# Group normalisation statistics moved to ScalarE, convolution bands over four slots, channel means in other PSUM banks

**Profiler page.** The page is one execution under the profiler, slowest core; times in us unless marked ns, Lnnn a source line. Parts: engine busy times, 40 slices in busy tenths (PEclk is TensorE's granted clock), DMA queues, the critical chain, the costliest instruction groups (busy, mean ns, idle before and its releaser), DMA issues. The chain is left out here.

```text
span 2440.7 us, 38536 instructions
## 1 busy us (share of the span) xinstructions
PE 2067.9 (85%) x11748; PEld 1344.8 (55%) x11748; DVE 1738.6 (71%) x3185; ACT 1311.8 (54%) x1706; POOL 1479.3 (61%) x1187
## 2 busy tenths in 40 slices
PE   3022468999998999999999999999869999999984
PEld 2000345666665666666666676666537666666642
DVE  2399877667888667888765655654325678999988
ACT  0021234566665466665666666655412577777784
POOL 0253455677786577876765555544334688888952
PEclk9999678999999899999999999999855799999998
DMA  1554532123232122221111111111021112333335
GB/s 51 122 144 110 142 96 54 36 78 97 80 97 74 39 69 75 70 71 51 52 52 44 44 47 50 36 30 30 17 80 41 34 35 73 97 103 95 97 97 175
DMA packets 122978, 175.98 MB, mean 72 GB/s; under 512 B 26774, under 2 KB 122523, under 8 KB 122779
## 3 DMA queue, kind: packets, MB, share of 16 engines
q1 hardware_dynamic: 122778, 173.53, 25.9%
HBM read 116.24 MB, written 57.19 MB: 71 GB/s over the span
## 5 line engine op out<-in xcount | busy, mean ns | idle before, releaser
L962 DVE SCALAR_TENSOR_TENSOR cv<-pad,taps,cv 128x448 f32<-128x448 f32 x448 | 343.7, 802 | 1.7
L1214 PE MATMUL hid_ps<-mid_y,up 98*128 98x448 f32 x672 | 289.1, 567 | 20.0 <-DVE mid_y L1005 17.7
L745 POOL TENSOR_TENSOR root<-var,consts 112x4 f32<-112x4 f32 x112 | 137.4, 1227 | 231.4 <-DVE var L1024 231.4
L1313 PE MATMUL yz_ps<-h,down 128*97 128x448 f32 x672 | 274.8, 545 | 0.0
L749 POOL TENSOR_TENSOR lo<-sq,hi 97x448 bf16<-97x448 f32 x112 | 115.8, 1034 | 172.4 <-ACT hi L829 172.4
L1103 PEld LDWEIGHTS x_ps<-consts,root 112*97 112x97 f32 x1344 | 168.3, 167 | 90.1 <-issue 63.3
L1537 DVE TENSOR_REDUCE g_top<-g_pre_ps 128x1 f32<-128x1344 f32 x105 | 163.5, 1557 | 67.9 <-PE g_pre_ps L1565 67.9
L818 ACT ACTIVATE h<-hid_ps 128x1344 f32<-128x1344 f32 x112 | 144.6, 1291 | 118.0 <-PE hid_ps L1214 117.3
L861 ACT ACTIVATE sq<-x 97x448 f32<-97x448 f32 x112 | 64.6, 577 | 265.7 <-DVE x L1070 265.7
L1103 PE MATMUL x_ps<-consts,root 112*97 112x112 f32 x1344 | 194.0, 267 | 13.7 <-POOL root L763 9.4
L1444 POOL TENSOR_SCALAR g_h_cut<-g_h 128x448 f32<-128x448 f32 x105 | 144.7, 1378 | 97.7 <-ACT g_h L1485 95.1
(11 more groups left out here) (244 smaller groups left out, 5511.4 us busy)
## 6 DMA issues: line engine op xcount, KB each, us to landing
sx<-in_x SPq DMA_DIRECT2D x336, 56.0 KB, 1.9
xb<-in_x SPq DMA_DIRECT2D x112, 168.0 KB, 3.5
xc<-conv_stream SPq DMA_DIRECT2D x112, 168.0 KB
xin<-in_x SPq DMA_DIRECT2D x112, 168.0 KB
ffn_stream<-x SPq DMA_DIRECT2D x105, 168.0 KB
g_x<-ffn_stream SPq DMA_DIRECT2D x105, 168.0 KB
g_xf<-ffn_stream SPq DMA_DIRECT2D x105, 168.0 KB, 2.6
out<-g_o SPq DMA_DIRECT2D x105, 168.0 KB, 2.5
```

The source lines that it names most:

```text
L745: tt(root3[:, :], var3[:, :], half, ALU.pow).then_inc(n3_pw, 1)
L962: ins = stt(o, src, taps[:, k, at_:at_ + 1], o, ALU.mult, ALU.add)
L1214: last = mm(hid_ps[:, m, 0:T], up[:, 128 * m:128 * m + 128], y2[0:CX, :], start=True, stop=True)
L1313: last = mm(y_ps[0:CM, 0:T], down[:, m, :], h[:, m, :], start=(m == 0), stop=(m == HB - 1))
```

**Old kernel.**

| What | us |
|---|---|
| median of 3 runs | 2439.37 |
| the profiled execution, its own time | 2442.63 |
| its span | 2440.7 |
| TensorE busy (matmul) | 2067.9 |
| VectorE busy | 1738.6 |
| GpSimd busy | 1479.3 |
| ScalarE busy | 1311.8 |
| a start of the gelu to the next, slots without convolution (1314.5 to 1326.1) | 11.6 |
| three starts of the gelu around the group step of block 3 | 779.4, 797.8, 817.7 |
| first start of the gelu | 350.2 |
| one squaring pass of ScalarE, 97x448 | 0.577 |
| one read of its accumulator | 0.187 |

**Computes.**

```python
def _gn(v, G=32, eps=1e-05):
    g = v.reshape(B_, G, C_ // G, H_, W_)
    m = jnp.mean(g, axis=(2, 3, 4), keepdims=True)
    s = jnp.var(g, axis=(2, 3, 4), keepdims=True)
    return ((g - m) / jnp.sqrt(s + eps)).reshape(v.shape)

# first block, on _gn(x)
s0, s1, s2 = jnp.split(x, NS, axis=1)
s1 = _dwconv(s1 + s0, dw_w0, dw_b0)
s2 = _dwconv(s2 + s1, dw_w1, dw_b1)
x = jnp.concatenate([s0, s1, s2], axis=1)
# then LN over channels, qkv, attention over channels, proj, LN, MLP with gelu

# the whole
x = x + _L0_conv_ref(_gn(x), ...)
t = _to_tokens(x)
t = t + _L1_attn_ref(_ln_t(t), ...)
t = t + _L1_ffn_ref(_ln_t(t), ...)
```

**Change tried.** The statistics become two ScalarE passes over each tile, `Identity` and `Square`, each with a sum accumulated on the way; VectorE sums these over the tiles and divides by the count. A band now takes four slots, in which each convolution does 3, 2, 2 and 2 taps, so that the bands of one block follow those of the block before without a gap. `FIRST_CONV` goes from 40 to 47, so the whole convolution starts 7 slots earlier and blocks follow every 28 slots as before; `CONV1` and `CSUM` shift with it. The mean matmuls write to banks 0 and 1 of `hid_ps` after the down product, instead of to `sm_ps` before it. The group steps come in two places of VectorE's slot, and the rings `s0` and `u` have one buffer less.

```diff
-    SXR, XBR, S0R, UR, CR, MR = 3, 2, 4, 3, 2, 2
+    SXR, XBR, S0R, UR, CR, MR = 3, 2, 3, 2, 2, 2
-    FIRST_CONV = 40
+    FIRST_CONV = 47
-        stats = sb(ctx, "stats", [128, 3, TILES, 6])
+        stats = sb(ctx, "stats", [128, 3, TILES, 2])
+        sx_out = sb(ctx, "sx_out", [128, 2, T])
-        G_DVE = ["aggr", "sq", "moment", "copy", "gsq", "gvar", "var", "shift"]
+        G_DVE = ["sums", "moments", "copy", "gsq", "gvar", "var", "shift"]
...
         def band_at(s, off):
             b, j = divmod(s + FIRST_CONV - off, BT)
-            return (TILES * b + j // 3, j % 3) if 0 <= b < BLOCKS and j < 3 * TILES else (None, None)
+            return (TILES * b + j // 4, j % 4) if 0 <= b < BLOCKS else (None, None)
+
+        def stats_at(s):
+            b, j = divmod(s + FIRST_CONV - STATS, BT)
+            return (TILES * b + j // 3, j % 3) if 0 <= b < BLOCKS and j < 3 * TILES else (None, None)
...
-        NORM, XSUM, CONV1, CSUM = -6, -5, 6, 10
+        NORM, XSUM, CONV1, CSUM = -6, -5, 7, 12
...
@@ ScalarE
-                            ac(mrow[k][:, n % MR, :], sm_ps[0:IB, 0:T], ACT.Identity).then_inc(m_act[k], 1)
+                            ac(mrow[k][:, n % MR, :], hid_ps[0:IB, k, 0:T], ACT.Identity).then_inc(m_act[k], 1)
...
                         ac(hi3[:, :], x3_t(all_ch, t), ACT.Square, scale=C ** -0.5).then_inc(n3_hi, 1)
+                    n, p = stats_at(s)
+                    if n is not None:
+                        k = 3 * n + p
+                        act.wait_ge(sx_in[k % SXR], 64 * uses(k, SXR))
+                        if n % TILES == 0:
+                            wait_n(act, g_dve, (n // TILES) * len(G_DVE) - len(G_DVE) + 1)
+                        wait_n(act, st_ok, 2 * k)
+                        ac(sx_out[:, 0, :], sx[:, k % SXR, :], ACT.Identity, accum_out=stats[:, p, n % TILES, 0:1]).then_inc(st_ok, 1)
+                        ac(sx_out[:, 1, :], sx[:, k % SXR, :], ACT.Square, accum_out=stats[:, p, n % TILES, 1:2]).then_inc(st_ok, 1)
@@ VectorE
+                TAPS = (((0, 1, 2), (3, 4, None), (5, 6, None), (7, 8, None)),
+                        ((0, 1, 2), (None, 3, 4), (None, 5, 6), (None, 7, 8)))
...
-                    if name == "aggr":
-                        dve.wait_ge(st_ok, 3 * TILES * (b + 1))
+                    if name == "sums":
+                        dve.wait_ge(st_ok, 6 * TILES * (b + 1))
                         wait_n(dve, g_pe, b)
-                        for a in range(3):
-                            last = nc.vector.bn_aggr(mv[:, a, :], stats[:, a].rearrange("p t s -> p (t s)"))
-                        end(last)
-                    elif name == "sq":
-                        end(tt(msq[:, :], mv[:, :, 0], mv[:, :, 0], ALU.mult))
-                    elif name == "moment":
-                        end(tt(mv[:, :, 1], mv[:, :, 1], msq[:, :], ALU.add))
+                        end(nc.vector.reduce_sum(mv[:, :, :], stats[:, :, :, :].rearrange("p a t s -> p a s t"), axis=AX.X))
+                    elif name == "moments":
+                        end(ts(mv[:, :, :], mv[:, :, :], 1 / N, None, ALU.mult))
...
-                        nc.vector.bn_stats(stats[:, p, n % TILES, :], sx[:, k % SXR, :]).then_inc(st_ok, 1)
+                    for off, names in ((GROUPS, ("sums", "moments")), (GROUPS + 1, ("gsq", "gvar", "var")), (GROUPS + 2, ("shift",))):
+                        b = block_at(s, off)
+                        if b is not None:
+                            for name in names:
+                                group_step(b, name)
...
@@ TensorE
                         wait(pe, h_ok, t)
+                        rows_read(s - 1)
                         for m in range(HB):
                             last = mm(hid_ps[:, m, 0:T], up[:, 128 * m:128 * m + 128], y2[0:CX, :], start=True, stop=True)
...
-                        wait_n(pe, m_act[1], csum_done(s))
-                        wait_n(pe, m_act[0], n)
-                        pe.wait_ge(xsum, 2 * n + 2)
-                        mm(sm_ps[0:IB, 0:T], const("image_mean"), xb[:, n % XBR, 2, :], start=True, stop=True).then_inc(m_pe[0], 1)
...
                         last.then_inc(down_ok, 1)
+                    n, p = band_at(s, XSUM)
+                    if p == 2:
+                        wait_n(pe, m_act[0], n)
+                        pe.wait_ge(xsum, 2 * n + 2)
+                        mm(hid_ps[0:IB, 0, 0:T], const("image_mean"), xb[:, n % XBR, 2, :], start=True, stop=True).then_inc(m_pe[0], 1)
+                    n, p = band_at(s, CSUM)
+                    if p == 0:
+                        wait_n(pe, m_act[1], n)
+                        pe.wait_ge(csum, n + 1)
+                        mm(hid_ps[0:IB, 1, 0:T], const("image_mean"), u[:, n % UR, :], start=True, stop=True).then_inc(m_pe[1], 1)
```

More of the change, by code:

```diff
@@ L676, in _ @@
                 for s in SLOTS:
-                    n, p = band_at(s - 1, STATS)
+                    n, p = stats_at(s - 1)
                     if n is not None and 3 * n + p + SXR < 3 * BANDS:
-                        sp.wait_ge(st_ok, 3 * n + p + 1)
+                        sp.wait_ge(st_ok, 2 * (3 * n + p + 1))
                         load_stats(3 * n + p + SXR)
@@ L694, in _ @@
                     n, p = band_at(s - 1, 0)
-                    if p == 2:
+                    if p == 3:
                         sp.wait_ge(tap[0], 9 * n + 9)
@@ L783, in _ @@
                         tt(xb[:, n % XBR, 2, :], xb[:, n % XBR, 1, :], xb[:, n % XBR, 2, :], ALU.add).then_inc(xsum, 1)
-                    n, p = band_at(s, 3)
+                    n, p = band_at(s, 4)
                     if p == 0:
@@ L939, in chains, with tap_of @@
                             b_step(i, name)
-                def tap_of(k, s, off, kw):
-                    n, kh = band_at(s, off)
-                    if n is None:
+                TAPS = (((0, 1, 2), (3, 4, None), (5, 6, None), (7, 8, None)),
+                        ((0, 1, 2), (None, 3, 4), (None, 5, 6), (None, 7, 8)))
+                def tap_of(k, s, off, place):
+                    n, p = band_at(s, off)
+                    if n is None or TAPS[k][p][place] is None:
                         return
-                    t = n % TILES
+                    t, at_ = n % TILES, TAPS[k][p][place]
+                    kh, kw = divmod(at_, 3)
                     ready = (in0, in1)[k]
[L948 to L955, removed]
+                    if at_ == 0:
+                        if n >= CR:
+                            dve.wait_ge(cv_st[k], 64 * (n - CR + 1))
+                            dve.wait_ge((usum, csum)[k], n - CR + 1)
+                        dve.wait_ge(ready, n + 1)
+                    if at_ == 6 and t < TILES - 1:
+                        dve.wait_ge(ready, n + 2)
                     o, src = as_rows(cv[k][:, n % CR, :]), rows(pad[k], t, kh, kw)
-                    at_ = 3 * kh + kw
                     wait_n(dve, tap[k], 9 * n + at_)
@@ L963, in tap_of, with pair_of_taps @@
                     ins.then_inc(tap[k], 1)
-                def pair_of_taps(s, kw):
-                    tap_of(0, s, 0, kw)
-                    tap_of(1, s, CONV1, kw)
+                def pair_of_taps(s, place):
+                    tap_of(0, s, 0, place)
+                    tap_of(1, s, CONV1, place)
                 def group_step(b, name):
@@ L1033, in _ @@
                     chains(s, 2, b=("proj",))
[L1034 to L1037, removed]
                     if has(s + LT):
@@ L1074, in _ @@
                         ts(var2[:, :], sm_ps[0:CH, VAR:VAR + NCH], 0.0, EPS_CONV, ALU.max, ALU.add).then_inc(n2_cp, 1)
+                    b = block_at(s, GROUPS)
+                    if b is not None:
+                        group_step(b, "copy")
                     chains(s, 1, b=("keyed",))
@@ L1085, in _ @@
                         stt(x3_t(all_ch, t), x_ps[0:CM, 0:T], proj1_b[:, 0:1], x3_t(all_ch, t), ALU.add, ALU.add).then_inc(f_x4, 1)
[L1086 to L1092, removed]
                     pair_of_taps(s + 1, 0)
@@ L1140, in e_link, with group_read @@
                     last.then_inc(e_pe, 1)
[L1142 to L1148, removed]
                 def rows_read(s):
-                    wait_n(pe, m_act[0], xsum_done(s))
+                    wait_n(pe, m_act[0], sum(1 for q in range(SLOTS[0], s + 1) if band_at(q, XSUM)[1] == 2))
                     wait_n(pe, m_act[1], sum(1 for q in range(SLOTS[0], s + 1) if band_at(q, CSUM)[1] == 0))
+                def group_read(s):
+                    b = block_at(s, GROUPS)
+                    if b is not None:
+                        pe.wait_ge(g_dve, at(b, G_DVE, "copy"))
                 def links(s, off, b=None, e=None):
@@ L1204, in _ @@
                         wait(pe, n2_cp, s)
-                        rows_read(s - 1)
+                        group_read(s - 1)
                     links(s, 1, b="gw", e="proj")
@@ L1317, in _ @@
                         wait(pe, n3_cp, s - 1)
```

(16 more changed lines are left out.)

**Effect.** Slower: a run takes 0.65% more time than it did.

The changed kernel takes 2456.44 us, the median of 4 runs (2456.03 to 2456.59), beside 2440.58 us for the kernel before on the same chip. The ratio is 1.0065, with a 95% interval of 1.0052 to 1.0078, so 16 us were lost.

What follows compares the result with a forecast made beforehand. The prediction took VectorE to set the pace in the opening and TensorE in the token slots. Its terms, 10 + 12 + 6 + 6 - 15, gave 19 us less, 2420 us, between 2388 and 2448.

Steps and rivals of the forecast that it cites:

- The means: Token slots: separate banks for the mean matmuls take away a 1.13 us wait and smaller ones elsewhere, 6 us less.
- The opening: Before the token slots: 27 us of statistics leave VectorE, 13 us of taps come forward; net gain put at 10 us.
- The group step: Block 3's step becomes shorter and is split, block 2's moves ahead of the token slots: 12 us less.
- Fewer taps a slot: Token slots: fewer convolution taps in each slot, 6 us less.
- The passes of ScalarE in the token slots: Two passes with accumulator reads ahead of the exponential, 0.7 us on each of 21 slots: 15 us more.
- The other side: ScalarE's 1.4 us delay all 21 slots in full and the load-bound opening gains nothing: about 2450 us.
- the 29 us for ScalarE: Token slots, slower case: ScalarE's 1.4 us delay each of the 21 slots in full, 29 us more.

**Why the prediction was wrong.**

The prediction gave 2420 us, 19 us less than before, as 10 + 12 + 6 + 6 - 15. The change costs 16 us. The main cause is a part that the prediction took for a gain: the two matmuls of the channel means were moved behind the down product, the second product of the MLP. With them put back ahead of it, and nothing else touched, the changed kernel took 2441.41 us in place of 2456.44, and cost 2.4 us over the kernel before in place of 15.9; with the means alone moved and given their new bank, the kernel before took 2453.81 us in place of 2438.85. So the place costs 13 to 15 us. The bands over four slots cost 9.3 us alone, and the statistics on ScalarE won 4.5 us alone.

**The means (predicted 6 us less, measured 13 to 15 us more).** This is the step that failed in its mechanism: the new place of the matmuls was put at nothing. The prediction saw one wait of 1.13 us between two matmuls that shared a bank, and priced only that. It did not ask what the matmul did for its place. The old place is ahead of the four short matmuls that spread a square root from GpSimd, and there the mean matmul lay in a wait of TensorE for that root. Behind the down product it has nothing to hide in, and delays the variance that follows. Between the 29th and the 61st token slot, where the changed kernel takes 17.3 us more than with the matmuls put back, 8.9 us come from slots that are 0.3 to 1.0 us longer, at most about the matmul's own 0.92 us. The other 8.4 us lie in four slots with a slow down product. In one of them TensorE stands 1.73 us for the root, its granted clock has a mean of 0.66 in the 5 us behind, and the product takes 4.07 us; with the matmul back in the gap the wait is 0.88 us, the clock 1.00 and the product 2.44 us. The longer gap does not explain the clock by itself: after a gap of 1.59 us in another slot the product took 2.42 us.

ScalarE, which walks its list in order, also stands longer ahead of its copy of the means: 93.7 us over the token slots in the changed kernel, 19.0 before and 4.0 with the matmuls put back. Most of that is idle time moved and not added; in the slot described the square behind the copy came 0.6 us late. What this alone costs no run shows.

The first token slot took 19.1 us in the changed kernel and 12.3 with the matmuls put back, but there the granted clock was at 0.50 from 355 to 360 us, before the mean matmul of the slot at 363.7 us, and at 1.00 in the other kernel, so it is open how much of it the place explains. No cost of the separate bank shows: with the early place in the new bank the kernel costs 2.4 us, where the bands and the statistics alone add up to 4.8.

**The opening (predicted 10 us less, measured 17 us more up to the first sum over a turned tile, where VectorE first works on tokens).** This step failed too, and by the most, 27 us. The prediction weighed 16 earlier taps at 13 us against 27 us of statistics that leave VectorE. Both terms were off. With the bands alone changed the first sum came 21.1 us later: 18 more taps (16.9 us) and 7 more statistics (4.4 us) lie ahead of it, because the second block starts seven slots earlier and the third block's statistics come along. That this is a cost of the four-slot bands in the opening was shown by giving the first two blocks three-slot bands again: 2453.90 in place of 2466.76 us, with the first sum 19.8 us earlier. And the statistics were not worth their duration on a full engine: taken alone from VectorE, 12.9 us of them, they brought the first sum no earlier (241.3 beside 239.9 us), since VectorE then waited 8.7 us for a store and 9.8 us for GpSimd. With the statistics put back on VectorE in the changed kernel, its first sum came at 263.7 us in place of 256.9: 17.3 us of them were worth 6.8. Of the 10.5 us between the two, 5.4 are more waits (16.8 in place of 11.4 us between 112 us and the first sum) and 2.7 longer taps; the last 2.4 us stay unassigned.

**The group step (predicted 12 us less for those of two blocks).** About right in size: two slots around that of block 3 took 25.8 us in place of 38.3, and TensorE no longer waits for VectorE there. Two things made this. With the bands alone the two slots took 29.9 us, as the step now falls where its tiny product takes 0.31 us in place of 2.41. The shorter arithmetic gave 3.1 us more: 28.9 us in the changed kernel with the statistics put back on VectorE, 25.8 without. With the statistics alone changed, the arithmetic did nothing for block 3, where the new small instruction took 2.97 us and the two slots 37.9; for block 2 the same instruction took 0.17 us and the two slots 29.5 in place of 36.1.

**Fewer taps a slot (predicted 6 us less).** Not borne out. The bands alone shortened the stretch from the first to the last gelu by 14.5 us, but the slots of the two group steps account for 18.8, and the others together grew by 4.3. The 14.5 us are less than the 21 us that the bands cost ahead of it.

**The passes of ScalarE in the token slots (predicted 15 us more).** Wrong. With the statistics alone on ScalarE the token slots were 9.7 us shorter in the trace, 6.6 of them at the group step of block 2, and the kernel 4.5 us quicker. The passes did delay the exponential: VectorE's waits for it grew from 30.7 to 52.7 us between 420 and 1750 us. But the slots did not grow with them, so this wait of VectorE was not on the path that sets the slot, and it was wrong to charge a delay of the exponential to every slot. The term also left out that each of these slots loses a `bn_stats` of 0.62 us on VectorE.

The other side that the prediction named, 2450 us by a late ScalarE and an opening that gains nothing, was half right: the opening gained nothing, ScalarE's passes were harmless. That 2450 lies near the measured time is luck, as the 29 us for ScalarE in it are not there. The range, 2388 to 2448 us, was too narrow above, as it had no term for a part that turns round.

**What to carry to other kernels.**

Before an instruction is moved in an in-order stream, look at what surrounds it at both places: a small matmul that stands in a wait is free there, and also keeps the engine's gap short; behind a product that the slot waits for, the same matmul cost up to its own time here, and more in the slots where the clock fell. A smoother spread of work over a periodic loop has a price in the first period, where the engine that is spread is full: count what it pulls ahead of the first useful slot. And when work leaves a full engine, read what that engine will meet next, a buffer not yet stored or an input not yet made, before its whole duration is booked as gain. A tiny instruction has no fixed price either: look at what GpSimd does beside it at the new place.

**What the runs showed of the hardware.**

A tap on VectorE lasts about as long as the GpSimd instruction beside it. Timeline of both, 205 to 216 us, in the changed kernel:

```profile
206.84 1.44 POOL L803 TENSOR_TENSOR u<-u,cv 128x448 f32<-128x448 f32 x1 [3.33 <-DVE cv L979]
207.21 1.32 DVE L977 TENSOR_SCALAR cv<-pad,taps,tap_b 128x448 f32<-128x448 f32 x1
208.24 1.27 POOL L786 TENSOR_TENSOR xb<-xb 128x448 f32<-128x448 f32 x1
...
208.45 4.41 DVE L979 SCALAR_TENSOR_TENSOR cv<-pad,taps,cv 128x448 f32<-128x448 f32 x3
209.66 1.32 POOL L789 TENSOR_TENSOR xb<-xb 128x448 f32<-128x448 f32 x1
...
210.94 1.43 POOL L795 TENSOR_TENSOR pad<-pad,cv 128x448 f32<-128x448 f32 x1
...
212.34 1.51 POOL L798 TENSOR_TENSOR u<-s,cv 128x448 f32<-128x448 f32 x1
```

Three taps take 4.41 us, 1.47 each, while GpSimd adds without a pause. With GpSimd idle, the timeline of the kernel before has six in 3.64 us, 0.61 each, and `bn_stats` at its usual length:

```profile
179.69 0.61 DVE L1060 BATCH_NORM_STATS2 stats<-sx 128x6 f32<-128x448 f32 x1
180.22 3.64 DVE L962 SCALAR_TENSOR_TENSOR cv<-pad,taps,cv 128x448 f32<-128x448 f32 x6
```

The Trainium skill, in "SBUF — State Buffer", section "SBUF: two separate sides", says that the port pair which VectorE and GpSimd share is an exclusive lock, held for the whole instruction by whichever starts first: a GpSimd instruction, or a VectorE instruction in a two-port mode or with two SBUF inputs (the latter only against a GpSimd instruction that reads SBUF). This trace agrees, 0.61 against 1.47 us. The statistics, with one input, kept a mean of 616 to 618 ns in the stretches read between 100 and 300 us.

The same shows on tiny work. With the statistics alone on ScalarE, a VectorE instruction over 6 elements a partition took 2.97 us (timeline of VectorE and GpSimd, 780 to 789 us), from just behind the start of the first of three GpSimd instructions in a row to the end of the third:

```profile
782.56 2.97 DVE L989 TENSOR_SCALAR mv<-mv 128x6 f32<-128x6 f32 x1
...
782.37 1.03 POOL L769 TENSOR_TENSOR lo<-sq,hi 97x448 bf16<-97x448 f32 x1
783.36 1.13 POOL L773 TENSOR_TENSOR xin<-x,xin 97x448 f32<-97x448 f32 x1
784.45 1.05 POOL L790 TENSOR_TENSOR pad<-pad,cv 128x448 f32<-128x448 f32 x1
```

In the changed kernel the same instruction took 0.65 us, until the GpSimd instruction beside it ended. Why it stood for three of them in the one case stays open. Not every GpSimd instruction holds it up: with the statistics alone on ScalarE, at the other group step, it took 0.17 us beside one over 4 elements a partition (timeline of VectorE and GpSimd, 411 to 418 us):

```profile
413.59 1.01 POOL L764 TENSOR_TENSOR root<-var,consts 112x4 f32<-112x4 f32 x1 [0.34 <-DVE var L1073]
...
414.11 0.17 DVE L989 TENSOR_SCALAR mv<-mv 128x6 f32<-128x6 f32 x1
```

So a small link of a chain that falls beside a run of GpSimd instructions can last as long as they do.
